# A vision tower's attention front: keys masked on chip instead of spread by DMA, recurrence output produced transposed, and another order of the tiles

### Which function is being tuned?

```python
h = einsum('bld,ed->ble', patches(x), tok_W) + tok_b                  # 64 x 16 x 256
def attn(x):                     # x = _layernorm(h); H=4, DK=64, DV=128
    normed = layernorm(x) * ln_w + ln_b
    q = l2norm(silu(normed @ Wq)) * DK ** -0.5;  k = l2norm(silu(normed @ Wk))
    v = silu(normed @ Wv);  beta = sigmoid(normed @ Wb)
    for t in range(16):          # per image and head, S is DK x DV
        S = S + k[t] (x) (beta[t] * (v[t] - k[t] . S));  o[t] = q[t] . S
    o = o * rsqrt(mean(o * o) + 1e-5) * o_norm_w
    return x + o @ Wo
h = h + attn(_layernorm(h))
def ffn(x):                      # x = _layernorm(h); 16 heads of 16, E=8, FF=1024
    q, k, v = x @ Wq + bq, x @ Wk + bk, x @ Wv + bv;  q, k = rope(q), rope(k)
    ao = softmax(q . k / 4) . v          # within an image, 16 keys
    x1 = layernorm(x + ao @ Wo + bo) * g1 + be1
    top2 of softmax(x1 @ Wg + bg), renormalised
    moe = sum over the 2 experts of weight * (gelu(x1 @ W1 + b1) @ W2 + b2)
    return layernorm(x1 + moe) * g2 + be2
return h + ffn(_layernorm(h))
```

### What was edited?

Scores no longer need keys spread over 2,048 columns by DMA. ScalarE copies the turned keys four times from PSUM, each time scaled by a 0/1 column that keeps one head of four, and scores contract over 64 rows. The recurrence output is computed transposed (values as the stationary operand); its squares are summed by products with a column of ones, and the root is applied per head after the output projection, in four VectorE additions. The solve of tiles 0 to 3 runs on VectorE with a reciprocal, its square roots on GpSimd; GpSimd takes the softmax scaling and the last shift; ScalarE takes the residual; the rates go tile by tile. `sm` and the queries have two buffers. The loop of slots is replaced by one explicit list of calls for each engine.

```diff
-            def keys_spread(t):
-                sp.wait_ge(S["qkT_ready"], t + 1)
-                if t >= 1:
-                    sp.wait_ge(S["score_mm"], t)
...
-                for h in range(8):
-                    sp.dma_start(into[MD * h:MD * h + MD, :, h, :], keys[MD * h:MD * h + MD, :, :]).then_inc(S["kexp_in"], 16)
...
+            def keys_out(t):
+                act.wait_ge(S["qkT_mm"], t + 1)
+                if t >= 1:
+                    act.wait_ge(S["score_mm"], t)
+                keys = bank(1, D, 2 * D).rearrange("p (g k) -> p g k", g=2)
+                for a in range(4):
+                    last = act.activation(kx[:, :, a, :], keys, ACT.Copy, scale=con[:, C_HEAD + a:C_HEAD + a + 1])
+                last.then_inc(S["keys_ready"], 1)
...
+                for g in range(2):
+                    for b in range(2):
+                        r = slice(64 * b, 64 * b + 64)
+                        for j in range(4):
+                            mm = pe.matmul(ps[32 * j:32 * j + 32, 3 + b, g * P:(g + 1) * P],
+                                           qT[t % 2][r, g * P + 32 * j:g * P + 32 * j + 32],
+                                           kx[r, g, :, 32 * j:32 * j + 32], start=False, stop=True, skip_group_check=True)
...
-                    mm = pe.matmul(bank(0, h * DV, (h + 1) * DV), xf[:, g * P:(g + 1) * P],
-                                   values[t][:, h * DV:(h + 1) * DV], start=True, stop=True)
+                    mm = pe.matmul(bank(0, h * DV, (h + 1) * DV), values[t][:, h * DV:(h + 1) * DV],
+                                   xf[:, g * P:(g + 1) * P], start=True, stop=True)
...
+            def square_sums(t):
+                pe.wait_ge(S["osq_ready"], t + 1)
+                for h in range(H):
+                    mm = pe.matmul(bank(7, h, h + 1), osq[:, h * P:(h + 1) * P], ones, start=True, stop=True)
+                mm.then_inc(S["oss_mm"], 1)
...
+            def add_heads(t):
...
+                for n, h in enumerate((2, 3, 0, 1)):
+                    if n >= 1:
+                        dve.wait_ge(S["h2_ready"], H * t + n)
+                    dve.scalar_tensor_tensor(hres[:, t, :], head_bank(h), orms[:, h:h + 1], hres[:, t, :],
+                                             ALU.mult, ALU.add).then_inc(S["h2_ready"], 1)
...
+            for t in range(2, NT):
+                values_out(t)
+                values_in(t)
+                w1_load(t)
+                if t < 6:
+                    w2_load(t + 2)
...
-            for s in range(LAST_SLOT + 1):
-                t0, t1, t2, t3, t4 = s, s - 1, s - 2, s - 3, s - 4
...
+            key_products(6); project_v(7); key_products(7); mixed_values(0); project_beta(7); square_sums(0)
+            mix_out(0); mixed_values(1); square_sums(1); turn_n3(0); mix_out(1); attn_qk(0); attn_v(0)
+            mixed_values(2); square_sums(2); turn_n3(1); mix_out(2); turn_ropes(0); attn_v(1); mixed_values(3)
+            attn_qk(1); square_sums(3); scores(0); turn_n3(2); attn_v(2); turn_ropes(1); mix_out(3); attn_qk(2)
+            scores(1); turn_probs(0); weigh_values(0); attn_out(0); turn_ropes(2); mixed_values(4); scores(2)
...
```

More of the change, by code:

```diff
@@ L40 @@
 W = 64
-LAST_SLOT = NT + 3
 EPS = 1e-5
@@ L56 @@
 C_KEYB = C_SIN + 16
-C_UP = C_KEYB + 32
+C_HEAD = C_KEYB + 32
+C_UP = C_HEAD + 4
 C_ONE = C_UP + P
@@ L206, in tower @@
         ssq = w2[:, o + 7936:o + 7968]
[L209 to L212, removed]
+        kx = work[:, 0:1024].rearrange("p (g a k) -> p g a k", g=2, a=4)
+        vbd = [work[:, 1024 + k * 1024:2048 + k * 1024] for k in range(2)]
+        sm = [work[:, 3072 + k * 512:3584 + k * 512] for k in range(2)]
+        pT, x1T = work[:, 4096:4608], work[:, 4608:4864]
+        osq, oT = nx1[:, :], sq
+        qT = [xgT_all[:, k * D:(k + 1) * D] for k in range(2)]
         flat_qk, flat_v = (v[:, :, :].rearrange("p c n -> p (c n)") for v in (wqk_a, wv_a))
@@ L411, in _ @@
             problems_in(0)
-            sp.wait_ge(S["emb_mm"], NT)
             solved_out(0)
             solved_in(0)
-            for s in range(LAST_SLOT + 1):
[L416 to L437, removed]
+            products_out(1)
+            problems_in(1)
+            sp.wait_ge(S["sq_ready"], NT)
+            w1_load(0)
+            values_out(0)
+            values_in(0)
+            w1_load(1)
+            values_out(1)
+            values_in(1)
+            solved_out(1)
+            solved_in(1)
+            for t in range(2, NT):
[4 more added lines that the diff above has]
+                    w2_load(t + 2)
+            sp.wait_ge(S["o_mm"], NT)
+            for t in range(NT - 1):
+                if t < 4:
+                    w2_load(t)
+                rows_kept(t)
             sp.wait_ge(S["route"], WEIGHTS)
@@ L487, in link @@
                 links[0] += 1
[L488 to L538, removed]
@@ new lines, in link, with solve_begin @@
+                ins.then_inc(S["solve1"], 1)
+                pool.wait_ge(S["solve1"], links[0])
+            tmp = small_sol[1][:, 0:64]
+            th, rate, diag, root, scale, gain = (small_sol[1][:, 64 + 16 * k:80 + 16 * k] for k in range(6))
+            gram = problem[1][:, 0:256].rearrange("p (a b) -> p a b", a=SEQ)
+            mix = problem[1][:, 256:512].rearrange("p (a b) -> p a b", a=SEQ)
+            square = [P, SEQ, SEQ]
+            def solve_begin():
+                pool.wait_ge(S["beta_in"], 16 * 2)
+                link(pool.tensor_scalar(rate, th, 0.5, 0.5, ALU.mult, ALU.add))
+                pool.wait_ge(S["g_in"], 16 * 2)
+                link(pool.tensor_scalar(diag, problem[1][:, 0:256:SEQ + 1], 1e-6, None, ALU.add))
+                link(pool.tensor_tensor(root, diag, negh, ALU.pow))
+                link(pool.tensor_tensor(scale, rate, root, ALU.mult))
+                link(pool.tensor_tensor(gain, scale, root, ALU.mult))
+                link(pool.tensor_tensor(gram, gram, rep(gain[:, :, None], square), ALU.mult))
@@ new lines, in residual, with exp_table, squares @@
+            def residual(t):
+                act.wait_ge(S["shift_ready"], 3 * (t // 4) + 3)
+                act.wait_ge(S["n2_ready"], t + 1)
+                act.activation(hres[:, t, :], hres[:, t, :], ACT.Identity, bias=shift[:, t:t + 1],
+                               scale=grow[:, t:t + 1]).then_inc(S["hres_ready"], 1)
+            def exp_table():
+                act.wait_ge(S["setup"], 5)
+                act.activation(spare_exp, spare_in, ACT.Exp)
+            def squares(t):
+                act.wait_ge(S["o_mm"], t + 1)
+                act.activation(osq, bank(0), ACT.Square).then_inc(S["osq_ready"], 1)
@@ new lines, in exponents, with turned_probs, weighed @@
+            def exponents(t):
+                act.wait_ge(S["centre"], 2 * t + 2)
+                act.activation(sm[t % 2], sm[t % 2], ACT.Exp, scale=MD ** -0.5).then_inc(S["exp_ready"], 1)
+            def turned_probs(t):
+                act.wait_ge(S["pT_mm"], t + 1)
+                if t >= 1:
+                    act.wait_ge(S["pv_mm"], t)
+                act.copy(pT, bank(5)).then_inc(S["pT_ready"], 1)
+            def weighed(t):
+                act.wait_ge(S["pv_mm"], t + 1)
+                if t >= 1:
+                    act.wait_ge(S["awo_mm"], t)
+                for c in range(DC):
+                    last = act.activation(aoT[:, c * P:(c + 1) * P], bank(5, c * P, (c + 1) * P), ACT.Identity,
+                                          bias=cols[:, BV + c:BV + c + 1])
+                last.then_inc(S["aoT_ready"], 1)
@@ new lines, in turned_x1 @@
+            def turned_x1(t):
+                act.wait_ge(S["x1T_mm"], t + 1)
+                if t >= 1:
+                    act.wait_ge(S["gate_mm"], t)
+                for c in range(DC):
+                    last = act.activation(x1T[:, c * P:(c + 1) * P], bank(6, c * P, (c + 1) * P),
+                                          ACT.Identity, bias=cols[:, BE1 + c:BE1 + c + 1],
+                                          scale=cols[:, G1 + c:G1 + c + 1])
+                last.then_inc(S["x1T_ready"], 1)
@@ new lines, in first_exponents @@
+            def first_exponents():
+                act.wait_ge(S["route"], 2)
+                act.activation(lg[:, 0:FIRST * E], lg[:, 0:FIRST * E], ACT.Exp).then_inc(S["logit_exp"], 1)
+            split(0)
+            for q in range(1, KC, 2):
+                turned_patches(0, q)
+            split(1); turned_patches(1, 0); turned_patches(1, 1); columns(); turned_norm(0)
+            turned_patches(1, 2); turned_patches(1, 3); turned_norm(1); turned_patches(1, 4); silu_v(0)
+            turned_patches(1, 5); silu_qk(0); turned_qk(0); silu_qk(1); residual(0); residual(1); turned_norm(2)
@@ L787, in embed, with turn_weight_rows @@
                 mm.then_inc(S["emb_mm"], 1)
+            def turn_weight_rows():
+                pe.wait_ge(S["rows_in"], 16 * 7)
```

(151 more changed lines are left out.)

743 lines of the change are left out of this document (295 added, 448 removed).

### Where does the old version spend its time?

One profiled execution on the slowest core, in us unless ns is written; L12 is line 12 of the kernel. 1 busy time (PEld: TensorE's weight loads), 2 busy tenths in 40 slices (PEclk: granted clock), 3 DMA queues, 4 the chain that ended last, 5 costly groups with the idle time before them and its releaser, 6 DMA issues.

```text
span 513.9 us, 7469 instructions
## 1 busy us (share of the span) xinstructions
PE 400.5 (78%) x2447; PEld 309.7 (60%) x2448; DVE 201.6 (39%) x505; ACT 152.9 (30%) x433; POOL 147.0 (29%) x215
## 2 busy tenths in 40 slices
PE   3899899266666096966876536899999999999992
PEld 3754654243343064634534324799999999999981
DVE  3433222113425024633642666633323332233386
ACT  3344124222323033423311110244333443344300
POOL 6120138317435023313301001133333333231102
PEclk9999899658768559979866655799999999999997
DMA  8990100231331403353554900111101110111142
GB/s 268 312 226 2 21 21 3 38 107 23 100 101 28 107 1 53 97 185 62 164 190 103 352 16 20 14 42 39 41 31 41 31 41 31 41 31 31 61 134 72
DMA packets 62734, 42.15 MB, mean 82 GB/s; under 512 B 36380, under 2 KB 57583, under 8 KB 62711
## 3 DMA queue, kind: packets, MB, share of 16 engines
q1 hardware_dynamic: 60390, 35.96, 25.3%
q0 software_dynamic: 2176, 5.77, 3.9%
q10 hardware_dynamic: 144, 0.13, 0.1%
HBM read 31.97 MB, written 8.82 MB: 79 GB/s over the span
## 4 chain that ended last, share of the span: by engine, by line
PE 59%; SPq 14%; DMA 8%; DVE 8%; POOL 4%; issue 4%; ACT 2%; POOLq 0%; DVEq 0%; ACTq 0%
PE ps L1079 16%; PE ps L1089 16%; PE ps L801 9%; SPq L404 7%; PE ps L785 4%; SPq L394 4%; PE ps L982 3%; DMA work<-xgT 3%; DMA values<-wv_a 3%; SPq L387 2%; PE ps L992 1%; PE ps L1054 1%; DMA w<-in_x 1%; DMA solved<-w 1%; PE ps L944 1%
## 5 line engine op out<-in xcount | busy, mean ns | idle before, releaser
L1089 PE MATMUL ps<-w,work 128*128 x368 | 83.3, 379 | 0.7 <-DVE work L1436 0.7
L1089 PEld LDWEIGHTS ps<-w,work 128*128 128x128 f32 x368 | 68.1, 190 | 9.4 <-issue 1.1
L464 POOL TENSOR_TENSOR misc<-misc 128x1 f32<-128x1 f32 (+2 forms) x40 | 29.3, 733 | 119.5 <-DVE misc L1149 46.2
L745 ACT ACTIVATE work<-ps,cols 128x128 f32<-128x128 f32 x184 | 49.9, 382 | 44.4 <-PE ps L1079 44.3
L1079 PEld LDWEIGHTS ps<-xgT,work 128*128 128x128 f32 x352 | 41.0, 192 | 1.3 <-issue 0.8
L574 POOL DMA_INDIRECT sq<-mixture_x,slot_tok x23 | 23.2, 1008 | 64.8 <-PE ps L1068 47.5
L1079 PE MATMUL ps<-xgT,work 128*128 128x128 f32 x352 | 41.2, 275 | 0.6 <-DVE xgT L1430 0.6
L580 POOL DMA_INDIRECT choices_y<-work,slot_row x21 | 20.8, 991 | 67.8 <-DVE work L1436 67.8
L1079 PE MATMUL ps<-xgT,wqk_a 128*128 128x128 f32 x192 | 38.3, 282 | 0.6 <-DVE xgT L1430 0.6
L1079 PE MATMUL ps<-xgT,wv_a 128*128 128x128 f32 x192 | 38.1, 281 | 0.0
L1430 DVE COPY xgT<-ps 128x256 f32<-128x256 f32 x23 | 9.8, 425 | 69.0 <-PE ps L1068 69.0
(11 more groups left out here) (223 smaller groups left out, 677.4 us busy)
## 6 DMA issues: line engine op xcount, KB each, us to landing
w<-in_L_ffn_W SPq DMA_DIRECT2D x16, 1024.0 KB, 5.6
w<-in_x SPq DMA_DIRECT2D x6, 512.0 KB, 8.0
choices_y<-w SPq DMA_DIRECT2D x1, 2048.0 KB
w<-choices_y SPq DMA_DIRECT2D x8, 256.0 KB, 4.7
values<-wv_a SPq DMA_DIRECT2D x32, 32.0 KB, 1.6
work<-values SPq DMA_DIRECT2D x32, 32.0 KB, 2.4
work<-xgT SPq DMA_DIRECT2D x64, 16.0 KB, 1.9
out<-w SPq DMA_DIRECT2D x8, 128.0 KB, 1.7
```

What stands on the lines that cost most here:

```text
L464: pool.tensor_tensor(dst, src, negh[:, 0:n], ALU.pow).then_inc(S[sem], 1)
L745: last = act.activation(gT[u][:, f * P:(f + 1) * P], bank(2 * u + f // 4, f % 4 * P, f % 4 * P + P), ACT.Gelu, bias=cols[:, ds(e * FC + (B ...
L1089: mm = pe.matmul(bank(6, 0, D), gT[u][:, f * P:(f + 1) * P], w2[:, ds(e * (FC * D) + f * D, D)], start=(f == 0), stop=(f == FC - 1))
```

### How fast was the old version?

| | |
|---|---|
| time, median of 2 runs | 518.89 us (518.89 to 518.9) |
| the profiled execution | 515.7 us, span 513.9 us |
| TensorE busy | 400.5 us, 78% |
| VectorE, ScalarE, GpSimd busy | 201.6, 152.9, 147.0 us |
| mean granted TensorE clock | 0.855 |
| DMA packets under 512 B | 36380 of 62734 |

### Did it help?

The edit saved 16.9% of the run time.

The kernel after takes 431.41 us (median of 2 runs, 431.28 to 431.54) where the kernel before takes 518.89: ratio 0.8312, 95% interval 0.8258 to 0.8365. Where the executions of one kernel fall into a faster and a slower group, the faster ones are given.

The account below looks back on a forecast made before the run. SyncE's queue was taken to pace the stage, TensorE the new one: start 95, eight tiles 120, drain 22, gates done near 237 instead of 299.7; some 60 us saved, 58 taken, giving 461 us, range 440 to 486.

Parts of the forecast that it names:

- SyncE's queue paces the stage: From 100 to 300 us: no engine full, value and key pieces issued serially at 0.6 us each, a slot lasting 19.0 us.
- In-order stalls make it 15 us a tile, and a drain of 22 us follows: New front: TensorE about 13 us a tile at a higher clock, 15 with stalls; eight tiles 120 us, last tiles' drain 22.
- Start at 95: First mixed product, at 99.7 before, starts at 95: the solve on VectorE begins a little later and ends 5 us sooner.
- The four masked copies: ScalarE writes them from PSUM in place of eight key copies, about 1.2 to 1.5 us a tile; scores wait on them.
- The head sums: VectorE sums added by the transposed recurrence output, about 1.3 us a tile.
- The values: Value pieces stay on SyncE's queue, 9 us a tile with landing, overlapped with other tiles.
- What follows keeps its length: After the gates, routing and the experts keep their length.
- The clock: TensorE's 16.5 us a tile at mean granted clock 0.73 falls to about 13 at a higher clock.
- A tile still costs 19 us: Rival: fixed engine order makes each tile wait through a chain of some 40 us; 522 us in all; slower given 0.02.

### Why the prediction had the direction right and the size wrong

**Main cause.** The kernel went from 518.9 to 431.4 us because two things came together: the eight key transfers a tile left SyncE's queue, and the calls of every engine stand in an order in which the new forms of the change do not wait for each other. Each without the other gave much less than 87.5 us:

| kernel | time, us | TensorE idle in the front, us |
|---|---|---|
| before | 518.9 | 67.4 |
| before, with masked keys alone | 485.5 | 45.2 |
| after, with its keys sent by DMA again | 484.5 | 61.3 |
| after, with its calls put back into slot order | 499.5 | 59.0 |
| after | 431.4 | 21.5 |

The front is the stretch from the first recurrence output to the end of the last gate product. So masked keys alone gained 34 us; without them the kernel after loses 53 us, and without its order 68. In slot order it took 491.7 us with the second solve moved up, and 495.9 and 502.1 us with another placement of the calls inside the slot.

**How far the order is shown.** It is shown for the new forms only: in slot order they close a serial round over TensorE and VectorE of 19.9 us a tile. In the kernel before the slot order was not what cost the later tiles: with masked keys its last slots took 13.3 us, with TensorE busy 24.4 of 26.6 us at a granted clock of 1.00. It had 28.3 us of idle time ahead of the recurrence output of tile 5, while the second solve ran in pieces through slots 1 to 3. From the first recurrence output to that of tile 5 it took 86.5 us, the kernel after 57.1 (9.0 idle). That is 29.4 of the 36.6 us by which the two fronts differ. How the 54 us between 485.5 and 431.4 divide among the order, the transposed output and the moved work is not shown, beyond 7.9 us for the first solve's engine.

**"SyncE's queue paces the stage": right.** It was read from the chain of waits, where issues of 0.6 us, twelve a tile on the two leading lines of the queue, stood one behind the other. Freeing it alone brought the last slots from about 19 to 13.3 us. The first tiles gained less: up to tile 5 the stretch went only from 97.7 to 86.5 us.

**"In-order stalls make it 15 us a tile, and a drain of 22 us follows": the step that failed in the front.** The forecast was 120 + 22 = 142 us; the front takes 132.2. TensorE was set at 13 us a tile, 104 in all, and was busy 110.7. Idle time was set at 38 us, 2 a tile for stalls and 22 for the drain, and came out at 21.5. The kernel after, cut at the last recurrence output:

```profile
83.35:160.97 77.62, 68.06 (x522) 52.48 (x523) 50.49 (x112) 30.65 (x72) 46.11 (x74) 0.89 0.43 108
160.97:215.55 54.58, 42.60 (x426) 31.25 (x426) 36.20 (x85) 20.63 (x54) 24.52 (x28) 0.81 0.70 211
```

Idle time is 9.6 us up to there and 12.0 behind it. The 13 us a tile came from TensorE's 132 us of busy time in the stretch, divided by eight, and those already held all of TensorE's work in the stretch, that of the last tiles too; so the drain could add only its idle time, which is 12.0 us and not 22. TensorE is busy 42.6 of the last 54.6 us.

**"Start at 95": mis-sized by 11.6 us, the largest part of the miss.** The first recurrence output starts at 83.35, not at 95. The forecast said that the solve would be quicker on VectorE, which it was (10.1 us instead of 17.1), but also that it would start a little later. It started earlier, at 64.4 instead of 75.4 us. In the kernel before, GpSimd had stood 6.1 us waiting for the statistics of the last patch tile (until 73.70), which came ahead of the solve in its list. With the solve back on GpSimd in the new lists, that step is done by 62.9, the solve starts at 65.0, the solved matrices go out at 81.9 us (74.5 after, 92.6 before), and the kernel takes 439.3 us. So of the 16.3 us by which the recurrence starts earlier, the solve's engine brings 8.5, and 7.9 us at the end of the kernel; the other 7.8 come with the new order of the start, of which no single part was tested.

**The rest of the miss.** Of the 29.6 us between forecast and measured time, 11.6 are the start and 9.8 the front. The forecast's own sum saved 62.8 us (299.75 less 237), and it took 57.9 of them: 4.9 more. The last 3.3 us come from setting spans against times: the median time before was 5.0 us above the profiled span, the one after 1.7.

**Smaller terms.** The four masked copies take 1.6 us of ScalarE a tile, where 1.2 to 1.5 were set. The head sums take four times 0.48 us of VectorE, less one addition of 0.41 that they replace: 1.5 us, where 1.3 were set. Neither size moved the forecast, which had no term for them. The values were said to be overlapped with other tiles; one of their stores was not, as it took 7.4 us to land (at 164.77), and TensorE was idle 3.6 of the 8.0 us around it.

**"What follows keeps its length": right**, 214.15 us before and after.

**The clock: allowed for, and by a little too much.** The forecast took TensorE's 16.5 us of work a tile, at a granted 0.73, down to 13 by a higher clock; for that the clock would have to be about 0.93. It was 0.86. By these numbers the old work at the new clock is 132.7 x 0.73 / 0.86, about 113 us (an estimate), so that the clock accounts for nearly all of the 22.0 us of shorter busy time in the front. What a clock is worth is seen in two kernels with the same matrix products: 135.4 us busy at a granted 0.72 in slot order, 104.2 us at 0.91 in the new order with the first solve on GpSimd. The projection pieces show the two levels: four of them take 3.7 us where the clock is low, 1.7 to 1.9 us where it is high (1.2 and 2.4 GHz). The clock was low in the kernels where TensorE was idle more. So idle time that was removed also shortened the work around it. This is a feedback and not a third cause.

**"A tile still costs 19 us": the named way to the other side, not in the kernel after.** A tile of that length came in the kernel with the new forms in slot order, 19.9 us, though that kernel took 499.5 us and not the 522 named; the new lists avoid it.

**What stays open.** The transposed recurrence output was not tried alone, nor the new order with the old output. In slot order the transposed output and the moves that came with it cost 14 us: masked keys with the old output took 485.5 us, the whole change in slot order 499.5, although its recurrence starts 16 us earlier. What the new output allows is that a tile's root is needed only after the output projection, and GpSimd's new list does use that: the root of tile 3 stands behind the softmax scaling of tile 0. Whether the new order would be possible or as quick without it was not run.

### What carries over to other kernels?

When a stage is paced by a queue of small transfers, freeing the queue gives only what the next constraint leaves: look for the round that the fixed order of calls closes across engines, and price both. An order that serves one form of a stage need not serve another. When the busy time of a whole stretch is the base of a sum, the work of the pipeline's end is already in it: add there only the idle time, not the full length. In these kernels a gap on TensorE cost more than its own length, as the products around it ran at a lower granted clock.

### What did the runs show of the hardware that was not expected?

**Products on 64 rows ran beside each other.** A tile's scores were 16 products of 256 columns over 128 rows in the kernel before, 1.93 us. They are 32 products of 128 columns over 64 rows now, on two halves of the rows and into two PSUM banks, and 0.60 us. Part of that is the clock. With the rest of the change in slot order they took 1.03 us in slots where four projection pieces take 3.73, the low clock's length, as in the kernel before (3.55). And the old form took 1.00 us in the kernel before with masked keys alone, in a slot at a granted clock of 1.00, where four projection pieces take 1.93:

```profile
190.54 1.00 PE ps L979 x16
```

So at the low clock the new form takes 1.03 instead of 1.93 us, and at the high one 0.60 instead of 1.00, for the same number of columns in all. That fits two halves running at once; what the second PSUM bank adds to it was not tried alone. The Trainium skill, TensorEngine Tiling (Array Packing), Key Properties, says that tiles of the array work independently, so that different ones can load weights and multiply in parallel; these rows agree.

**VectorE and GpSimd slowed each other.** The rotary product of VectorE (two inputs in SBUF, 128x256) in the kernel before and after; the figures are the shortest, median and longest in ns:

```profile
L1312 DVE TENSOR_TENSOR wv_a<-wqk_a,con x16: 409/411/1489, 119.5 to 268.3; 128x256 f32<-128x256 f32 x16
```

```profile
L1302 DVE TENSOR_TENSOR wv_a<-wqk_a,con x16: 412/855/1525, 100.4 to 192.3; 128x256 f32<-128x256 f32 x16
```

GpSimd's rotary product in the kernel before and after:

```profile
L550 POOL TENSOR_TENSOR wqk_a<-wqk_a,con x8: 1267/1270/1503, 119.5 to 266.2; 128x512 f32<-128x512 f32 x8
```

```profile
L549 POOL TENSOR_TENSOR wqk_a<-wqk_a,con x8: 1263/1508/1512, 100.4 to 192.0; 128x512 f32<-128x512 f32 x8
```

And one pair of the kernel after, from the two timelines:

```profile
192.00 1.83 DVE L1302 TENSOR_TENSOR wv_a<-wqk_a,con 128x256 f32<-128x256 f32 x2
```

```profile
192.05 1.51 POOL L549 TENSOR_TENSOR wqk_a<-wqk_a,con 128x512 f32<-128x512 f32 x1 [1.43 <-DVE wqk_a L1293]
```

The two VectorE products span 1.83 us where two at the median of before take 0.82, while GpSimd runs beside them from the start. In the kernel before, the softmax of another tile lay between the bias that GpSimd's product waits for and this product: at 191.72 us GpSimd began, it was done at 192.99, and VectorE began at 193.46. The Trainium skill, SBUF — State Buffer, Who interferes with whom, says that a VectorE instruction with two SBUF inputs contends with a GpSimd instruction that reads SBUF; this pair agrees. Over 16 products the excess is 7.9 us of VectorE time (14.5 us busy against 6.6 at the median of before), spread over the front; what it costs at the end was not tested.
